# Fourth query weights split behind step 1's outputs and loaded one place earlier, with another cut of the cached keys and values

## The chip, the cores and the metric

The kernel runs on the 8 cores of one Trainium2 chip, one sequence to a core, without communication. Its time is the device time of the slowest core, in microseconds (us); the median of 3 runs is given. The engines of a core are TensorE (PE: MATMUL, with its weight loads as PEld), VectorE (DVE), ScalarE (ACT), GpSimd (POOL) and SyncE (SP), which only issues transfers here; a core has 16 DMA engines.

## The reference

```python
x = x + einsum('bij,bkj->bik', x, weight[adapter_ids])          # x: (8, 128, 512)
q = rope(rmsnorm(x @ Wq.T) * q_norm_w)                          # 32 heads of 128
k = rope(rmsnorm(x @ Wk.T) * k_norm_w); v = x @ Wv.T            # 8 groups of 128
k_all = concat([k_cache[block_table], k]); v_all = concat([v_cache[block_table], v])
scores = q @ k_all.T / sqrt(128), masked with -1e30 beyond the sequence's cached length
x = x + softmax(scores) @ v_all @ Wo.T                          # 512 cached + 128 new keys
```

All data are float32. Four query heads share a group's keys and values.

## The kernel before

A core works on 128 positions in eight groups (four query heads, one key and one value head each). Products that need more than one pass are made of a rounded high part and a low part (value minus high part), so that each weight tile is copied once by ACT (the high part) and subtracted once by DVE or POOL (the low part).

`run_steps` (L79) calls `step(n)` on every engine for n from -1 to 8. In step n, TensorE makes the scores of group n, projects keys, values and queries of group m = n + 1, and for group p = n - 1 turns the probabilities, multiplies them by the values and ends with `project_out(p)` (L1286 to L1300): 12 matmuls of 512 columns, 4 with `wo_lo`, 4 with `wo_hi`, and 4 with `oT_lo`. The query weights of groups 0 to 2 are used whole in float32 (NATIVE = 3); from group 3 on TensorE reads `w_hi` and `w_lo`, made one step ahead: `wq_high(m + 1, c)` for the four chunks c on ACT (L562), `wq_low` for chunks 0 and 1 on DVE (L820) and for chunks 2 and 3 on POOL (L399).

Each engine runs its own program in order and waits on semaphores. What the change and the prediction touch:

- SP (L312 to L361) issues the weight loads. `load_w(g)` loads group g's key and value columns (512 KB, L322) and then its query columns (1024 KB, L323) into slot g % 2; for g from 2 to 4 it first waits until group g - 2's queries are projected. `load_wo(g)` loads the output weights (1024 KB, L330) and waits, for g from 2 on, for `project_out(g - 2)`. The order is w1, w2, wo0, wo1, w3, w4, wo2, then the cached keys of groups 4 to 7 written to memory and read back in turned form (L352, L354, which wait for four gathers), w5, wo3, w6, and so on.
- POOL gathers the pages of the cache by indirect transfers of 128 rows: four for cache part 0 (`gather_kv(0, ...)`, at the start), four for part 1 and four for the keys of groups 4 to 7 (`gather_kt`). These are placed between its arithmetic in `first_rotations`, `first_scores` and steps 1 and 2. Part 0 holds the keys of groups 0 and 1 and the values of group 0 (1536 bytes to a row), part 1 the keys of groups 2 and 3 and the values of groups 1 to 7 (4608 bytes). `kv_loaded[part]` must have all four gathers of a part before any reader starts: `turn_cached_keys(m)` on TensorE (L1261) and `cached_v_high(n)` on POOL (L451), which in step 1 reads the values of group 1.
- At the end of POOL's step 1 stand `rope_sum_q(2, 0)`, `inverse_rms_q(2)`, `cached_v_low(1)`, `wo_low(0, 2)`, `wo_low(0, 3)`, two `normalise`, `wq_low(3, 2)` and `wq_low(3, 3)`.
- At the end of ACT's step 1 stand `wq_high(3, 0)`, which waits for group 3's query weights, then `outputs_high(0)` (the high part of the attention output, without which `project_out(0)` can't start), the high parts of group 2's keys and queries, `exponent(1, 3)` and `wq_high(3, 1)` to `wq_high(3, 3)`. Step 2 begins on ACT with `wo_high(1, 0)`, which waits for `project_out(0)` and for wo1.

Of the kernel before, what the change touches and what calls it, by code (L numbers as in the profile page):

```python
# [18 lines left out]
HEADS, GROUPS, DIM = 32, 8, 128  # L19
# [4 lines left out]
HC = HID // P  # L24
# [15 lines left out]


KT_FROM = 4
KV_PARTS = (((0, 2), (0, 1)), ((2, KT_FROM), (1, GROUPS)))


def kv_width(part):
    return sum((b - a) * DIM for a, b in KV_PARTS[part])


def key_columns(g):  # L50

    part = next(i for i, ((_, end), _) in enumerate(KV_PARTS) if g < end)
    at = (g - KV_PARTS[part][0][0]) * DIM
    return part, slice(at, at + DIM)


def value_columns(g):

    part = next(i for i, (_, (_, end)) in enumerate(KV_PARTS) if g < end)
    keys, values = KV_PARTS[part]  # L60
# [23 lines left out]
def adapter_paged_attention(nc, x_t, ints, adapter_w_t, qkv_w_t, out_w_t, q_norm_w, k_norm_w, kv_cache0, kv_cache1, kt_cache,  # L84
                            inv_freq, kt_turned, out):
    with ExitStack() as ctx:
# [224 lines left out]
        @block.sync  # L311
        def _(sp):  # L312
            def load_w(g):
                s = g % 2
                if 2 <= g < NATIVE + 2:

                    sp.wait_ge(q_done, Q_PIECES * (g - 1))
                elif g >= NATIVE + 2:
                    sp.wait_ge(kv_done, g - 1)
                    sp.wait_ge(wq_lo_dve, wq_dve_before(g - 1))  # L320
                    sp.wait_ge(wq_lo_pool, wq_pool_before(g - 1))
                sp.dma_start(w_raw[:, s, :, QW:], qkv_w_t[g, :, :, QW:]).then_inc(wkv_loaded[s], 16)  # L322
                sp.dma_start(w_raw[:, s, :, 0:QW], qkv_w_t[g, :, :, 0:QW]).then_inc(wq_loaded[s], 16)  # L323

            def load_wo(g):
                s = g % 2
                if g >= 2:

                    sp.wait_ge(out_done, g - 1)
                sp.dma_start(wo_raw[:, s, :, :], out_w_t[g]).then_inc(wo_loaded[s], 16)  # L330

            sp.dma_start(ints_sb[:, :], ints).then_inc(ints_loaded, 16)
            sp.dma_start(rows[:, HALF + DIM:], k_norm_w.partition_broadcast(1)).then_inc(rows_loaded, 16)
            sp.dma_start(xT[:, :, :], x_t).then_inc(x_loaded, 16)


            sp.wait_ge(adapter_loaded[0], 16)
            sp.dma_start(w_raw[:, 0, :, QW // 2:QW], qkv_w_t[0, :, :, QW // 2:QW]).then_inc(wq_loaded[0], 16)

            sp.wait_ge(wq_loaded[0], 16)  # L340
            load_w(1)
            load_w(2)
            load_wo(0)
            load_wo(1)

            for g in range(3, GROUPS + 3):
                if g - 3 >= 2:
                    load_wo(g - 3)
                if g == KT_AHEAD:

                    sp.wait_ge(kt_gathered, 16 * CC)
                    sp.dma_start(kt_turned.rearrange("(c p i) k -> p c (i k)", c=CC, p=P), kt_rows).then_inc(kt_stored, 16)  # L352
                    sp.wait_ge(kt_stored, 16)
                    sp.dma_start(kt_raw[:, :, :], kt_turned.rearrange("(i d) k -> d i k", d=DIM)).then_inc(kt_loaded, 16)  # L354
                if g < GROUPS:
                    load_w(g)
            for j in range(2):

                half = slice(j * HID // 2, (j + 1) * HID // 2)
                sp.wait_ge(out_ready, j + 1)  # L360
                sp.dma_start(out[:, half], out_sb[:, half]).then_inc(stored, 16)  # L361
            sp.wait_ge(stored, 32)

        @block.gpsimd
        def _(pool):
# [17 lines left out]
            def gather_kv(part, chunks):  # L383
                for c in chunks:
                    pool.indirect_dma_start(kv_raw[part][:, c, :], None, kv_caches[part],
                                            bass.IndirectOffsetOnAxis(ap=kv_at[:, c:c + 1], axis=0)
                                            ).then_inc(kv_loaded[part], 16)

            def gather_kt(n, spot):

                counts = [(step, i, count) for step, spots in KT_GATHERS.items() for i, count in enumerate(spots)]
                first = sum(count for step, i, count in counts if (step, i) < (n, spot))
                here = sum(count for step, i, count in counts if (step, i) == (n, spot))
                for i in range(first, first + here):
                    pool.indirect_dma_start(kt_rows[:, i, :], None, kt_cache,
                                            bass.IndirectOffsetOnAxis(ap=kv_at[:, i:i + 1], axis=0)
                                            ).then_inc(kt_gathered, 16)
# [11 lines left out]
            def normalise(n, h):  # L409
                pool.wait_ge(inv_done, QPG * n + h + 1)  # L410
                row = probs[:, n % 2, h, :]
                pool.tensor_scalar(row, row, row_inv[:, n % 2, h:h + 1], 1.0, ALU.mult, ALU.mult).then_inc(normed, 1)  # L412
# [29 lines left out]
            def inverse_rms_q(m, i=0):  # L442

                _, a, b = q_banks(m)[i]
                inverse_rms(m, slice(a, b), q_squared, Q_PIECES * m + b // HPP, q_turns(m) + i, q_mean_done, q_rstd_done)
# [21 lines left out]
            def first_rotations():  # L467
                inverse_rms_k(0)
                inverse_rms_q(0, 0)
                cached_v_high(0)  # L470
                gather_kv(1, range(0, 1))
                inverse_rms_q(0, 1)
                gather_kv(1, range(1, 2))
                cached_v_low(0)

            def first_scores():

                normalise(0, 0)
                inverse_rms_k(1)
                gather_kv(1, range(2, 3))  # L480
                normalise(0, 1)
                rope_sum_k(1)
                normalise(0, 2)
                gather_kv(1, range(3, CC))
                inverse_rms_q(1, 0)
                gather_kt(0, 0)
                normalise(0, 3)
                rope_sum_q(1, 1)
                inverse_rms_q(1, 1)
                gather_kt(0, 1)  # L490

            def last_scores():

# [63 lines left out]
        def _(act):  # L557
# [135 lines left out]
            def step(n, cur, prev, nxt):  # L693
                m, p = n + 1, n - 1
                w = m + 1 < GROUPS
                if m == 0:
                    first_rotations()
                    return
                if n == 0:
                    first_scores()  # L700
                    return
                if n == LAST:
                    last_scores()
                    return
                if n == GROUPS:
                    last_values()
                    return
                if prev and n > 1:
                    wo_high(p, 0)
                    wo_high(p, 1)  # L710
                if cur:
                    exponent(n, 0)
                if nxt:
                    square_k(m)
                if prev:
                    probs_high(p, 0)
                    probs_high(p, 1)
                    if n == 1:
                        queries_high(1, 1)
                    else:  # L720
                        wo_high(p, 2)
                if nxt:
                    square_q(m, 0)
                if cur:
                    exponent(n, 1)
                if prev:
                    probs_high(p, 2)
                    if n > 1:
                        wo_high(p, 3)
                if cur:  # L730
                    exponent(n, 2)
                if nxt:
                    square_q(m, 1)
                if n == 1:

                    wo_high(p, 0)
                if prev:
                    probs_high(p, 3)
                if n == 1:
                    wo_high(p, 1)  # L740
                if prev:
                    probs_high(p, 4)
                if n == 1:
                    wo_high(p, 2)
                    wo_high(p, 3)
                if w and m > 0:
                    wq_high(m + 1, 0)
                if prev:
                    outputs_high(p)
                if nxt:  # L750
                    cached_keys_high(m)
                    new_keys_high(m)
                    queries_high(m, 0)
                if cur:
                    exponent(n, 3)
                if w:
                    for c in range(1, HC):
                        wq_high(m + 1, c)

            run_steps(step)  # L760
# [659 lines left out]
NATIVE = 3  # L1420
WQ_DVE = 2

KT_GATHERS = {0: (1, 1), 1: (0, 1), 2: (0, 1)}
KT_AHEAD = 5
Y_HALF = HC // 2 * SEQ
WO_DVE = 2
# [53 lines left out]
```

## Time and profile before

| | |
|---|---|
| median of 3 runs | 171.84 us (171.79 to 172.9) |
| the profiled execution | 172.25 us |
| span of its slowest core (core 7) | 170.4 us |
| spans of the 8 cores | 165.1 to 170.4 us |
| busy on core 7 | PE 159.3, PEld 138.6, POOL 130.8, DVE 121.2, ACT 108.6 us |
| DMA | 29.02 MB, mean 170 GB/s |

The span of a core is the time from its first to its last instruction. The profile's page is of core 7; every row below is of core 7 unless it says otherwise. Durations on PE overlap a little, as matmuls are pipelined. In brackets behind an instruction stands the idle time of its engine ahead of it and what ended that. A DMA's "us to landing" is counted from the start of its issue.

### The profile page before, as it was taken

To read this page: it belongs to the slowest core of one execution; us is meant where nothing else is said; L and a number is where in the kernel's file an instruction comes from. 1 tells how busy PE (TensorE), PEld (TensorE's weight loads), DVE (VectorE), ACT (ScalarE), POOL (GpSimd) and SP (SyncE) were. 2 spreads that over 40 slices of the span, in tenths; PEclk is the share of its full clock that TensorE was granted. 3 is DMA by queue.
4 is the path that set the end of the run, shared out by engine and by line. 5 is a ranking of instruction groups with operands and counts; after the bars stand their busy time and mean duration, and the time that the engine had idled before them with its cause. 6 is when DMAs were issued, how large, how long until landed. Compare 5 with 4: busy or idle time off the path is not lost.

```text
span 170.4 us, 2832 instructions; the slowest of 8 cores (165.1 to 170.4 us)
## 1 busy us (share of the span) xinstructions
PE 159.3 (93%) x924; PEld 138.6 (81%) x924; DVE 121.2 (71%) x291; ACT 108.6 (64%) x294; POOL 130.8 (77%) x152
## 2 busy tenths in 40 slices
PE   6999998969964999999999999999999999999991
PEld 2498797858853899989988999899989998987890
DVE  3733785964764588688778878798979997788731
ACT  3223564564726668697678966797778876796530
POOL 6873689894695867999599969999899989993060
PEclk9999899999998799998899889999999999999999
DMA  3989689999999461719999868052005200520001
GB/s 32 318 208 294 166 231 316 335 352 330 309 342 254 132 211 62 246 48 260 260 311 345 258 177 200 0 158 92 0 0 160 90 0 0 171 83 0 0 0 62
DMA packets 12868, 29.02 MB, mean 170 GB/s; under 512 B 884, under 2 KB 5750, under 8 KB 11830
## 3 DMA queue, kind: packets, MB, share of 16 engines
q1 hardware_dynamic: 10706, 22.55, 44.2%
q0 software_dynamic: 1616, 5.77, 11.1%
q10 hardware_dynamic: 532, 0.53, 1.0%
q8 instruction: 7, 0.11, 0.3%
q14 instruction: 7, 0.06, 0.2%
HBM read 27.53 MB, written 1.31 MB: 169 GB/s over the span
## 4 chain that ended last, share of the span: by engine, by line
PE 69%; DMA 26%; ACT 2%; SPq 1%; issue 0%; DVE 0%; DVEq 0%
DMA w_raw<-qkv_w_t 22%; PE ps_late L1173 6%; PE ps_early L1228 5%; PE ps_out L1295 5%; PE ps_out L1299 5%; PE ps_out L1296 5%; PE ps_early L1255 4%; PE ps_early L1248 4%; PE ps_early L1249 4%; PE ps_scores L1124 4%; PE ps_scores L1129 4%; PE ps_scores L1137 4%; PE ps_turn L1228 3%; DMA probs<-adapter_w_t,adapter_at 3%; PE ps_late L1181 3%; PE ps_late L1180 3%
## 5 line engine op out<-in xcount | busy, mean ns | idle before, releaser
L412 POOL TENSOR_SCALAR probs<-probs,row_inv 128x640 f32<-128x640 f32 x32 | 34.0, 1063 | 7.9 <-DVE row_inv L849 7.6
L841 DVE CUSTOM_DVE_ANT_0 probs<-ps_scores,mask,rstd 128x640 f32<-128x640 f32 x28 | 24.7, 881 | 11.8 <-PE ps_scores L1137 11.5
L579 ACT ACTIVATE probs<-probs,lowest 128x640 f32<-128x640 f32 x32 | 26.7, 834 | 9.7 <-DVE lowest L841 9.7
L406 POOL TENSOR_TENSOR wo_lo<-wo_raw,wo_hi 128x512 fp32r<-128x512 f32 x16 | 20.6, 1294 | 13.3 <-ACT wo_hi L574 13.3
L1173 PE MATMUL ps_late<-w_raw,yT 128*128 128x256 f32 x96 | 23.1, 386 | 2.3 <-DMA w_raw<-qkv_w_t 2.2
L1173 PEld LDWEIGHTS ps_late<-w_raw,yT 128*128 128x128 f32 x96 | 17.7, 191 | 4.9 <-DMA w_raw<-qkv_w_t 2.7
L574 ACT ACTIVATE wo_hi<-wo_raw 128x512 fp32r<-128x512 f32 x32 | 19.0, 634 | 4.0 <-PE ps_out L1299 4.0
L853 DVE TENSOR_TENSOR pT_lo<-ps_early,pT_hi 128x512 fp32r<-128x512 f32 x22 | 15.2, 690 | 4.2 <-ACT pT_hi L587 4.2
L1295 PE MATMUL ps_out<-wo_lo,oT_hi 128*128 128x512 f32 x32 | 13.7, 427 | 3.6 <-ACT oT_hi L655 3.6
L827 DVE TENSOR_TENSOR wo_lo<-wo_raw,wo_hi 128x512 fp32r<-128x512 f32 x16 | 14.4, 915 | 1.2 <-ACT wo_hi L574 1.2
L437 POOL TENSOR_TENSOR rstd<-mean_sq,minus_half 128x1 f32<-128x1 f32 (+2 forms) x18 | 13.5, 752 | 1.5
L587 ACT ACTIVATE pT_hi<-ps_early 128x512 fp32r<-128x512 f32 x22 | 13.2, 598 | 2.1 <-PE ps_early L1228 2.1
L401 POOL TENSOR_TENSOR w_lo<-w_raw,w_hi 128x512 fp32r<-128x512 f32 x10 | 14.4, 1458 | 0.0
L1124 PE MATMUL ps_scores<-kT_hi,qT_hi 128*128 128x320 f32 x54 | 14.3, 347 | 0.0
L567 ACT ACTIVATE w_hi<-w_raw 128x512 fp32r<-128x512 f32 x20 | 11.6, 645 | 4.3 <-DMA w_raw<-qkv_w_t 4.3
L592 ACT ACTIVATE squares<-ps_late 128x128 bf16<-128x128 f32 x28 | 7.4, 268 | 10.6 <-PE ps_late L1182 5.8
L1228 PE MATMUL ps_early<-ident,probs 128*128 128x128 f32 x88 | 13.6, 279 | 0.0
L1248 PE MATMUL ps_early<-pT_hi,vc_lo 128*128 128x512 f32 (+1 forms) x32 | 13.3, 415 | 0.0
L1296 PE MATMUL ps_out<-wo_hi,oT_hi 128*128 128x512 f32 x32 | 13.2, 412 | 0.0
L430 POOL TENSOR_TENSOR roped<-term_a,term_b 128x128 f32<-128x128 f32 (+2 forms) x14 | 11.7, 834 | 1.4 <-DVE term_b L875 1.4
L1228 PEld LDWEIGHTS ps_early<-ident,probs 128*128 128x128 f32 x88 | 11.1, 143 | 1.9 <-POOL probs L412 0.2
L1137 PE MATMUL ps_scores<-kT_hi,qT_lo 128*128 128x320 f32 x54 | 12.5, 314 | 0.0
(177 smaller groups left out, 443.5 us busy)
## 6 DMA issues: line engine op xcount, KB each, us to landing
wo_raw<-out_w_t SPq DMA_DIRECT2D x8, 1024.0 KB, 6.2
w_raw<-qkv_w_t SPq DMA_DIRECT2D x7, 1024.0 KB, 12.6
w_raw<-qkv_w_t SPq DMA_DIRECT2D x8, 512.0 KB, 10.0
kt_turned<-kt_raw SPq DMA_DIRECT2D x1, 1024.0 KB, 5.0
w_raw<-qkv_w_t ACTq DMA_DIRECT2D x1, 512.0 KB, 5.9
w_raw<-qkv_w_t POOLq DMA_DIRECT2D x1, 512.0 KB, 7.2
probs<-x_t SPq DMA_DIRECT2D x1, 256.0 KB, 3.7
out<-out_sb SPq DMA_DIRECT2D x2, 128.0 KB, 2.0
```

The lines of the kernel that those rows point to most:

```text
L406: pool.tensor_tensor(wo_lo[:, h, :], wo_raw[:, g % 2, h, :], wo_hi[:, h, :].bitcast(F32), ALU.subtract).then_inc(wo_lo_pool, 1)
L412: pool.tensor_scalar(row, row, row_inv[:, n % 2, h:h + 1], 1.0, ALU.mult, ALU.mult).then_inc(normed, 1)
L574: act.activation(wo_hi[:, h, :], wo_raw[:, g % 2, h, :], ACT.Copy).then_inc(wo_hi_done, 1)
L579: act.activation(row, row, ACT.Exp, bias=lowest[:, n % 2, h:h + 1], scale=-1.0, accum_out=row_sum[:, n % 2, h:h + 1]).then_inc(exp_done, 1)
L841: dve.tensor_tensor_reduce(probs[:, s, h, :].rearrange("p (j k) -> p j k", j=2), score_banks(n, h)[:, :, 0:KHALF], mask[:, :].rearrange("p ...
L1124: pe.matmul(banks[:, j, 0:KHALF], qT_hi[:, h, :], kT_hi[:, keys[j]], start=True, stop=False)
L1137: last = pe.matmul(banks[:, j, 0:KHALF], qT_lo[:, h, :], kT_hi[:, keys[j]], start=False, stop=True)
L1173: last = pe.matmul(psum, yT[:, c, :], w_raw[:, m % 2, c, columns], start=(c == 0), stop=(c == HC - 1))
L1228: last = pe.transpose(turn_bank(p, c)[:, h * SEQ:(h + 1) * SEQ], probs[:, p % 2, h, c * P:(c + 1) * P], ident[:, :])
L1248: pe.matmul(bank_pv, lo, pT_hi[:, c, columns], start=(c == 0), stop=False)
L1295: pe.matmul(ps_out[:, :], oT_hi[:, h, :], wo_lo[:, h, :], start=(p == 0 and h == 0), stop=False)
L1296: pe.matmul(ps_out[:, :], oT_hi[:, h, :], wo_hi[:, h, :], start=False, stop=False)
```

## The change

Three things are changed together.

1. SP loads w3 before wo1: the order becomes w1, w2, wo0, w3, wo1, w4, wo2 and on as before.
2. In ACT's step 1, `wq_high(3, 0)` is no longer ahead of `outputs_high(0)`; all four chunks now stand behind `exponent(1, 3)`. From step 2 on the order is as before.
3. The values of group 1 move to cache part 0 (now 2048 bytes to a row; part 1 has 4096). The second gather of part 1 moves from the end of `first_rotations` into `first_scores`, the third and fourth to later places in it, and the gathers of the turned keys go from two in step 0 and one in step 1 to one and two. The number of gathers and the bytes in all stay the same.

```diff
-KV_PARTS = (((0, 2), (0, 1)), ((2, KT_FROM), (1, GROUPS)))
+KV_PARTS = (((0, 2), (0, 2)), ((2, KT_FROM), (2, GROUPS)))
...
             load_w(1)
             load_w(2)
             load_wo(0)
-            load_wo(1)
-
-            for g in range(3, GROUPS + 3):
-                if g - 3 >= 2:
-                    load_wo(g - 3)
+            load_w(3)
+
+            for g in range(4, GROUPS + 3):
+                load_wo(g - 3)
                 if g == KT_AHEAD:
...
                 cached_v_high(0)
                 gather_kv(1, range(0, 1))
                 inverse_rms_q(0, 1)
-                gather_kv(1, range(1, 2))
                 cached_v_low(0)

             def first_scores():

                 normalise(0, 0)
                 inverse_rms_k(1)
-                gather_kv(1, range(2, 3))
+                gather_kv(1, range(1, 2))
                 normalise(0, 1)
                 rope_sum_k(1)
                 normalise(0, 2)
+                gather_kv(1, range(2, 3))
+                inverse_rms_q(1, 0)
                 gather_kv(1, range(3, CC))
-                inverse_rms_q(1, 0)
-                gather_kt(0, 0)
                 normalise(0, 3)
                 rope_sum_q(1, 1)
                 inverse_rms_q(1, 1)
-                gather_kt(0, 1)
+                gather_kt(0, 0)
...
-                if w and m > 0:
+                if w and n > 1:
                     wq_high(m + 1, 0)
                 if prev:
                     outputs_high(p)
...
                 if w:
-                    for c in range(1, HC):
+                    for c in range(1 if n > 1 else 0, HC):
                         wq_high(m + 1, c)
...
-KT_GATHERS = {0: (1, 1), 1: (0, 1), 2: (0, 1)}
+KT_GATHERS = {0: (1,), 1: (1, 1), 2: (0, 1)}
```

## Rows read from the trace of the kernel before

**Rows 1.** The cores: span and mean granted TensorE clock of each.
```profile
core 3: 169.8 us, clock 0.963
core 6: 170.2 us, clock 0.966
core 7: 170.4 us, clock 0.967
```

**Rows 2.** The chain of waits, core 7: start us, us, what.
```profile
32.59 19.81 DMA w_raw<-qkv_w_t
52.42 0.63 ACT w_hi L567
...
53.38 0.50 PE ps_out L1295
...
57.98 0.29 PE ps_scores L1124 x2
...
72.74 0.24 PE ps_out L1295
...
74.59 0.91 PE ps_out L1299 x4
75.49 0.29 PE ps_scores L1124 x2
```

**Rows 3.** The waits, core 7: us in total, times, longest.
```profile
PE ps_out L1295 <- ACT oT_hi L655: 3.6, 1, 3.6
PE ps_late L1173 <- DMA w_raw<-qkv_w_t: 2.2, 2, 1.7
```

**Rows 4.** Windows, core 7: stretch, its us, PE PEld DVE ACT POOL busy (instructions), PEclk, DMA share, GB/s.
```profile
8.00:13.00 5.00, 5.00 (x34) 4.75 (x34) 1.84 (x9) 1.42 (x2) 3.92 (x5) 1.00 0.94 226
32.00:35.00 3.00, 3.00 (x17) 2.45 (x17) 2.13 (x7) 1.38 (x7) 2.76 (x4) 1.00 1.04 350
53.40:58.00 4.60, 4.60 (x14) 3.65 (x15) 3.35 (x7) 3.71 (x9) 2.11 (x2) 0.63 0.62 180
77.70:85.40 7.70, 7.70 (x52) 7.36 (x52) 5.84 (x15) 5.44 (x17) 5.56 (x7) 0.81 0.96 252
```

**Rows 5.** The timeline of core 7 around the end of step 1.
```profile
38.56 1.99 PE L1173 MATMUL ps_late<-w_raw,yT 128*128 128x256 f32 x8 [1.69 <-DMA w_raw<-qkv_w_t]
49.18 0.60 PE L1278 MATMUL ps_late<-ident,roped 128*128 128x128 f32 x4
50.10 2.48 POOL L406 TENSOR_TENSOR wo_lo<-wo_raw,wo_hi 128x512 fp32r<-128x512 f32 x2
55.41 1.70 ACT L567 ACTIVATE w_hi<-w_raw 128x512 fp32r<-128x512 f32 x3
```

**Rows 6.** DMA issues of w3's queries (32.6) and w5's queries (76.7), by window: KB, us to landing.
```profile
w_raw<-qkv_w_t SPq DMA_DIRECT2D x1, 1024.0 KB, 19.8
w_raw<-qkv_w_t SPq DMA_DIRECT2D x1, 1024.0 KB, 11.4
```

**Rows 7.** The timeline of POOL and SP: the moved gather, part 1's last, and w5's load.
```profile
22.64 1.03 POOL L385 DMA_INDIRECT kv_raw<-kv_cache,kv_at  x1 [0.19 <-issue]
26.96 1.05 POOL L385 DMA_INDIRECT kv_raw<-kv_cache,kv_at  x1 [0.19 <-issue]
30.25 1.22 POOL L385 DMA_INDIRECT kv_raw<-kv_cache,kv_at  x1 [0.17 <-issue]
76.74 2.62 SPq L323 DMA_DIRECT2D w_raw<-qkv_w_t  x1
```

**Rows 8.** The timeline of ACT in step 3.
```profile
88.38 0.63 ACT L567 ACTIVATE w_hi<-w_raw 128x512 fp32r<-128x512 f32 x1
```

**Rows 9.** The timeline of core 3: the wait for part 1, then the pair of step 1.
```profile
44.59 0.62 POOL L456 TENSOR_SCALAR vc_hi<-kv_raw 128x512 fp32r<-128x512 f32 x1 [2.12 <-DMA kv_raw<-kv_cache,kv_at]
49.72 2.48 POOL L406 TENSOR_TENSOR wo_lo<-wo_raw,wo_hi 128x512 fp32r<-128x512 f32 x2
55.88 1.68 PE L1299 MATMUL ps_out<-wo_hi,oT_lo 128*128 128x512 f32 x4
```

## The prediction

> **What bounds the kernel now.** I read the span of each core first, then the chain of waits, then windows and the timeline where the chain leaves TensorE. Cores 7, 6, 3 lie within 0.6 us of each other [rows 1], so an edit must help all of them. In the chain of core 7 [rows 2] TensorE follows itself from 57.98 to the end but for crumbs; ahead of that stands one long transfer, w3's queries, issued at 32.59 and read by ACT at 52.42. Behind it in the same program stand `outputs_high(0)` and then TensorE's `project_out(0)` at 53.38. TensorE had nothing to do for 3.6 us [rows 3]: its last turns end at 49.18 + 0.60 = 49.78 [rows 5]. A second cost hides in the chain: `project_out(0)` runs from 53.38 to 57.98, 4.60 us, and the same twelve matmuls one step later from 72.74 to 75.49, 2.75 us [rows 2]. The window 53.4 to 58.0 has a granted clock of 0.63, thus mostly the 1.2 GHz level, right behind the idle stretch [rows 4]; 1.85 us is lost to it. An earlier wait is the one at 38.56: `project_q(2, 0)` waited 1.69 us for w2's queries [rows 5]; the second of the two waits in [rows 3] is w1's, 0.5 us (2.2 - 1.7).
>
> **Part by part, on core 7.**
>
> *ACT's order.* `outputs_high(0)` no longer waits for w3. Its input is complete before TensorE's turns, so it is done by about 49.8, and the 3.6 us of idleness and its slow clock both lose their cause. What is late next: `project_out(0)` also needs `wo_lo` of heads 2 and 3 from POOL. POOL makes this pair from 50.10 to 52.58 [rows 5] and is busy before it with `cached_v_low(1)`; nothing in the change shortens that. TensorE can therefore run the matmuls of heads 0 and 1 (4 x 0.23 = 0.9 us, a quarter of a microsecond apart as in 74.59 - 72.74 over 8 = 0.23 [rows 2]) from 49.8, head 2 when half of the pair is there (51.34), head 3 at 52.58. Behind 52.58 remain 2 matmuls of 0.23 and the last four, 0.91 [rows 2]: 1.37. It ends at 53.95 instead of 57.98: **4.0 us** gained. That takes the 2.4 GHz level as granted throughout, since TensorE now has pieces of work at 49.8, 51.3 and 52.6, and no hole is above about 1.2 us (52.58 - 51.34). I cannot see that in a row; the bounds are no slow stretch at all (0) and the same one as now (1.85 us).
>
> *ACT behind it.* ACT's share of the step, from `wq_high(3, 0)` at 52.42 to the end of the last three at 55.41 + 1.70 = 57.11 [rows 2, 5], is 4.7 us. It now starts with `outputs_high(0)` at about 49 and ends near 54, with w3 first read near 51.4. w3's queries landed at 32.6 + 19.8 = 52.4 [rows 6] with wo1's 1 MB ahead of them on the queue; at the 350 GB/s of [rows 4] that is 3.0 us, so now 49.4: 2 us in hand. DVE's and POOL's `wq_low(3, ...)` follow and end near 56.7 on POOL (52.58, two `normalise` and the pair of 2.5 us); TensorE wants them in `project_q(3, 0)`, some 4 us into step 2. Cost 0.
>
> *wo1 behind w3.* The bytes ahead of wo1's end are those that were ahead of w3's, so it lands near 52.4. ACT wants it at the start of step 2, near 54. Cost 0, with 1.6 us in hand; w4 keeps its place behind both. SP only issues, and wo1's issue now stands behind the wait of w3 for `project_q(1)`, which ended at 32 while the queue was still busy with w2 and wo0.
>
> *The gathers.* One part 1 gather leaves 22.64 for about the place of 26.96, the next goes there to 30.25, the last goes 2 us further [rows 7]; a gather of turned keys moves behind them. Each carries 0.52 to 0.59 MB, 1.5 to 1.7 us of the queues at 350 GB/s. Ahead of w2's queries this takes away about one gather and the thinner rows of the others (0.2 MB), some 2 us, more than the 1.69 waited. Bounds: nothing gained (0), or all of 1.69. I take all of it, by the rate. Part 1's last gather landed at 30.25 + 11.2 = 41.4 (us to landing as its window gives it) and would land near 43.5; its first reader is now `turn_cached_keys(2)` on TensorE at 48, so that costs nothing. On core 3 POOL's `cached_v_high(1)` waited 2.12 us for part 1 [rows 9]; group 1's values are now in part 0, so that wait goes. POOL issues as many gathers as before (about 1.05 us each [rows 7]); one more stands ahead of `normalise(1, 0)`, which has until step 2.
>
> *Part 0 is wider.* 4 x 64 KB = 0.26 MB more must pass in the stretch from 8 to 17 us, in which the queues are full (0.94 at 226 GB/s [rows 4]): between 0.26/350 = 0.7 and 0.26/226 = 1.2 us of transfer time. w0's second half shares the queues there and w1 is issued behind it, and w1's queries were already 0.5 us late on core 7. Bounds for TensorE: 0 and 1.2; I take 0.6, since w0 shares the queues with only part of the extra bytes. This delay is partly swallowed where w2's wait was: the net early gain is 1.69 - 0.6 = **1.1 us**.
>
> *Sum.* 4.0 + 1.1 = 5.1, span 170.4 - 5.1 = 165.3. Core 6 has the same shape and a span only 0.2 below. Core 3: POOL's pair ends at 52.20, plus 1.37 is 53.57, against 55.88 + 1.68 = 57.56 [rows 9], 4.0; with up to 2.1 from the removed wait, less 0.4 early, 5.7, span 164.1. So the slowest is again near **165.3**. The profiled execution took 172.25 with a span of 170.4, 1.85 around it; it stands 0.41 above the median of 171.84. 165.3 + 1.85 - 0.41 = **166.7 us**.
>
> **The rivals.**
>
> A. *The slow clock stays.* TensorE's work between 49.8 and 52.6 is thin and the clock still falls to 1.2 GHz. For it: core 7's fell after a hole of 3.6 us, and 1.4 us in 2.8 are still idle. Against: no single hole is half as long. Price 1.85: 168.6.
>
> B. *More of the 0.81 clock.* In the window 77.7 to 85.4 the granted clock is 0.81 with TensorE busy all along [rows 4], which is neither of the two levels; 7.7 x 0.19 = 1.5 us lost. A kernel without the hole may earn one or two more such stretches: 168.2 to 169.7. The Trainium skill (TensorE: Matmul & The Clock Gate, Seeing it yourself) has a peak-current limiter that takes a die to 13/16 of the clock when three or more of its cores run dense matmuls, and holds it while the load lasts. By it a gap filled on every core speaks for longer slow stretches, and this case's 0.81 is that value; but the profile has long stretches at 1.00 under the same load, so it doesn't hold here throughout.
>
> C. *Given back in step 3.* w5's queries are issued at 76.74, land 11.4 us later at 88.1, and ACT reads them at 88.38, ahead of `outputs_high(2)` [rows 6 to 8]: 0.25 us in hand. They hang on the turned keys' gathers, store and load ahead of them on SP, all of which move with POOL and TensorE of step 2. If these transfers don't come 5 us earlier because w4, wo1 and wo2 are still on the queues, ACT waits there as it did in step 1. Price 1 to 3 us: 167.7 to 169.7.
>
> D. *Little gain.* w3 is not earlier on the queue, as the displaced gathers take its room, and ACT waits at `wq_high(3, 0)` ahead of `wo_high(1, 0)` and `exponent(2, 0)` instead: the hole moves to step 2. Together with a w2 no earlier, 2 to 3 us are left: 169 to 170.5.
>
> E. *Slower.* wo1 is the last of the three loads and ACT's first instruction of step 2 waits for it, with `exponent(2, 0)`, `square_k(3)` and `probs_high(1, 0)` behind, and TensorE behind these. It has to land about 1 us after 54 to be felt, and the kernel is slower than before only if it lands beyond 60, over 1% slower beyond 62: 173.5. For it: under the old order a load of this size took 19.8 us to land [rows 6]. Against: the byte count above, which puts it at 52.4.
>
> **The numbers.** Forecast 166.7 (its own range 165.2 to 168.2) 0.55; A 0.12; B 0.12; C 0.11; D 0.06; E 0.04. Below lies the case of w2's whole gain, no price for part 0 and a second slow stretch gone: 165.0. The range 165.0 to 169.8 leaves out E, most of D and the tails of the rest. About 1% (1.7 us) is what a measurement of this kernel can tell from no change. Faster by over 1% means below 170.1: the forecast, A, B, C and half of D, less a margin, 0.88; within 1% 0.08; slower 0.04.
>
> **What would show it.** Step by step in the profile after: ACT's `oT_hi` for group 0 directly behind the last values' matmul; TensorE's wait in `project_out(0)` ended by POOL's `wo_lo`, about 1.5 us in all; `project_out(0)` in about 4 us from its first matmul and at 1.00 of the clock; w3's queries landed by 50 and wo1's by 53; no wait for w_raw on `project_q(2, 0)`; no POOL wait for part 1 on core 3; `project_out(7)` some 5 us earlier. The prediction is wrong if the wait for w2 stays, if the clock falls around 54, if a wait for w_raw stands in step 3, or if the stretches at 0.81 grow.

## The result, and the profile after

| | before | after |
|---|---|---|
| median | 172.12 us of 4 (171.79 to 172.9) | 168.56 us of 4 (166.47 to 169.99) |
| the profiled execution | 172.25 us | 169.26 us |
| its slowest core | core 7, 170.4 us | core 5, 167.5 us |
| core 7 in it | 170.4 us | 164.3 us |

The ratio after to before is **0.9705 [0.9614, 0.9797]**, 5.1 us of 172. The forecast was 166.7 against 171.84, which is 5.1 too. The ratio leaves out executions more than 1.5% above the quickest of the same kernel, of the four after the profiled one (169.26 us) and that of 169.99, so it lies below the medians' quotient (0.979, which is 3.6 us). The slowest cores of the two that are left took 166.0 and 164.7 us, where 165.3 was forecast; 167.5, the slowest core of the profile below, is more than either.

The page of the profile after (of core 5): span, busy times, the granted clock in 40 slices (9 is full speed), and the chain of waits by engine.
```profile
span 167.5 us, 2832 instructions; the slowest of 8 cores (163.2 to 167.5 us)
PE 157.3 (94%) x924; PEld 136.2 (81%) x924; DVE 122.9 (73%) x291; ACT 108.7 (65%) x294; POOL 131.1 (78%) x152
PEclk9999999699999999999999999999999999999999
PE 67%; DMA 17%; POOL 7%; ACT 3%; DVE 2%; issue 1%; SPq 0%; DVEq 0%
```

The cores of the kernel after: span and mean granted clock.
```profile
core 3: 166.2 us, clock 0.988
...
core 5: 167.5 us, clock 0.989
core 6: 163.4 us, clock 1.000
core 7: 164.3 us, clock 1.000
```

Where cores 3, 6 and 7 lay within 0.6 us of each other [rows 1], core 5 now stands 3 to 4 us above most others, and core 3 is the next. Core 7 is compared with core 7 first, since the forecast was worked out on it; then comes core 5.

Core 7 after, waits (us in total, times, longest).
```profile
ACT w_hi L565 <- DMA w_raw<-qkv_w_t: 1.6, 1, 1.6
PE ps_out L1293 <- POOL wo_lo L405: 1.3, 2, 0.8
PE ps_late L1171 <- DMA w_raw<-qkv_w_t: 1.2, 2, 1.0
PE ps_out L1293 <- ACT oT_hi L653: 0.3, 1, 0.3
```

Core 7 after, timeline (start, us, instruction, and in brackets the idle time ahead of it with what ended it).
```profile
27.73 1.99 PE L1171 MATMUL ps_late<-w_raw,yT 128*128 128x256 f32 x8 [1.04 <-DMA w_raw<-qkv_w_t]
33.72 1.03 SPq L323 DMA_DIRECT2D w_raw<-qkv_w_t  x1
37.79 1.89 PE L1171 MATMUL ps_late<-w_raw,yT 128*128 128x256 f32 x8
47.68 0.66 ACT L653 ACTIVATE oT_hi<-ps_early 128x256 fp32r<-128x256 f32 x2 [0.44 <-PE ps_early L1253]
49.23 2.53 POOL L405 TENSOR_TENSOR wo_lo<-wo_raw,wo_hi 128x512 fp32r<-128x512 f32 x2
50.36 2.20 ACT L565 ACTIVATE w_hi<-w_raw 128x512 fp32r<-128x512 f32 x4
50.66 0.47 PE L1293 MATMUL ps_out<-wo_lo,oT_hi 128*128 128x512 f32 x1 [0.81 <-POOL wo_lo L405]
51.82 0.50 PE L1293 MATMUL ps_out<-wo_lo,oT_hi 128*128 128x512 f32 x1 [0.45 <-POOL wo_lo L405]
53.31 0.45 PE L1122 MATMUL ps_scores<-kT_hi,qT_hi 128*128 128x320 f32 x2
...
84.62 0.63 ACT L565 ACTIVATE w_hi<-w_raw 128x512 fp32r<-128x512 f32 x1 [1.61 <-DMA w_raw<-qkv_w_t]
```

Core 7 after, the DMA issues at 33.72 and 34.79 (w3's queries, wo1): KB, us to landing.
```profile
w_raw<-qkv_w_t SPq DMA_DIRECT2D x1, 1024.0 KB, 15.8
wo_raw<-out_w_t SPq DMA_DIRECT2D x1, 1024.0 KB, 17.7
```

Core 7 after, the window of `project_out(0)`, columns as in [rows 4].
```profile
48.70:53.30 4.60, 3.33 (x15) 2.16 (x13) 4.19 (x9) 3.85 (x9) 4.60 (x4) 1.00 0.98 299
```

**Core 7.** ACT makes `oT_hi` at 47.68, right behind the last values' matmul; the 3.6 us of [rows 3] are gone. What ends TensorE's waits in `project_out(0)` is POOL's pair, 0.81 and 0.45 us. Step 2's scores start at 53.31 instead of 57.98 [rows 2]: 4.7 us of the core's 6.1. The window of those matmuls has a granted clock of 1.00 where [rows 4] has 0.63. w3's queries land at 33.72 + 15.8 = 49.5, ahead of ACT's read at 50.36; wo1 lands at 34.79 + 17.7 = 52.5. `project_q(2, 0)`, which waited 1.69 us [rows 5], starts at 37.79 with no wait. The rest of the 6.1 us, 1.4, comes later, where no row shows a gain by the change: core 7 of the kernel before has two stretches at 0.81 behind 58 us, around the one of [rows 4] (0.85 granted over the 10 us from 76) and later (0.84 over the 9 us from 94), about 2.9 us lost in all, and no core of the kernel after has one. Part of these 2.9 us is lost again elsewhere.

Core 5 after, waits.
```profile
PE ps_late L1171 <- DMA w_raw<-qkv_w_t: 3.5, 2, 3.1
```

Its timeline, the matmuls behind that wait.
```profile
30.05 3.34 PE L1171 MATMUL ps_late<-w_raw,yT 128*128 128x256 f32 x8 [3.13 <-DMA w_raw<-qkv_w_t]
```

Two windows of it.
```profile
26.00:30.00 4.00, 0.93 (x7) 0.66 (x5) 1.84 (x7) 1.46 (x5) 3.05 (x7) 1.00 0.99 305
30.00:34.00 4.00, 3.95 (x12) 3.33 (x13) 0.00 (x0) 0.57 (x4) 1.79 (x2) 0.57 1.00 342
```

The DMA issue of w1's queries on it, at 18.33: KB, us to landing.
```profile
w_raw<-qkv_w_t SPq DMA_DIRECT2D x1, 1024.0 KB, 11.7
```

**Core 5.** The slowest core now has its hole one stage earlier. w1's queries, 1 MB issued at 18.33, took 11.7 us to land; on core 7 the same load, issued at 18.58, took 9.1. TensorE stood 3.13 us, and the clock granted behind it fell to 0.57 in the mean of 4 us (the 1.2 GHz level for most of it): the eight matmuls took 3.34 us instead of the 1.99 of core 7. That is about 2 us of waiting and 1.4 to 1.7 us of slow clock more than on core 7.

**Core 3.** The second slowest, at 166.2 us, has nothing of this: w1's queries took 6.3 us on it, the least of the eight, and TensorE didn't wait for them. Its hole lies ahead of the first projections (timeline):
```profile
15.39 5.38 PE L1171 MATMUL ps_late<-w_raw,yT 128*128 128x256 f32 x16 [2.36 <-ACT yT L663]
```
On cores 1, 2, 4, 5 and 6 the same sixteen matmuls take 3.69 us, at the full clock; here it was 0.68 over the 5.4 us from 15.4.

### The profile page after: what moved, and what is told of

Its sections match the earlier page's. It is cut to its first block, busy times and chain, and to the rows that moved or that the text cites. A ratio compares the mean times of both kernels' runs of the same rounds, so it can differ in the third digit from the quotient of the medians.

```text
span 167.5 us, 2832 instructions; the slowest of 8 cores (163.2 to 167.5 us)
## 1 busy us (share of the span) xinstructions
PE 157.3 (94%) x924; PEld 136.2 (81%) x924; DVE 122.9 (73%) x291; ACT 108.7 (65%) x294; POOL 131.1 (78%) x152
## 4 chain that ended last, share of the span: by engine, by line
PE 67%; DMA 17%; POOL 7%; ACT 3%; DVE 2%; issue 1%; SPq 0%; DVEq 0%
DMA w_raw<-qkv_w_t 13%; PE ps_late L1171 7%; PE ps_early L1226 5%; PE ps_early L1253 4%; PE ps_out L1297 4%; PE ps_early L1246 4%; PE ps_early L1247 4%; PE ps_out L1293 4%; PE ps_out L1294 4%; PE ps_scores L1127 4%; PE ps_scores L1122 4%; PE ps_scores L1135 4%; PE ps_turn L1226 3%; DMA probs<-adapter_w_t,adapter_at 3%; PE ps_late L1180 3%; PE ps_late L1179 3%
## 5 line engine op out<-in xcount | busy, mean ns | idle before, releaser
L1171 PE MATMUL ps_late<-w_raw,yT 128*128 128x256 f32 x96 | 24.1, 398 | 3.6 <-DMA w_raw<-qkv_w_t 3.5
L1171 PEld LDWEIGHTS ps_late<-w_raw,yT 128*128 128x128 f32 x96 | 18.3, 197 | 6.5 <-DMA w_raw<-qkv_w_t 4.0
L825 DVE TENSOR_TENSOR wo_lo<-wo_raw,wo_hi 128x512 fp32r<-128x512 f32 x16 | 15.3, 969 | 1.2 <-ACT wo_hi L572 1.2
L400 POOL TENSOR_TENSOR w_lo<-w_raw,w_hi 128x512 fp32r<-128x512 f32 x10 | 14.9, 1505 | 0.0
L429 POOL TENSOR_TENSOR roped<-term_a,term_b 128x128 f32<-128x128 f32 (+2 forms) x14 | 11.7, 837 | 1.1 <-DVE term_b L873 1.1
L1294 PE MATMUL ps_out<-wo_hi,oT_hi 128*128 128x512 f32 x32 | 12.5, 392 | 0.0
L1253 PE MATMUL ps_early<-pT_lo,vc_hi 128*128 128x512 f32 (+1 forms) x32 | 12.3, 386 | 0.0
L1127 PE MATMUL ps_scores<-kT_lo,qT_hi 128*128 128x320 f32 x54 | 12.3, 308 | 0.0
```

The lines of the kernel that those rows point to most:

```text
L1127: pe.matmul(banks[:, j, 0:KHALF], qT_hi[:, h, :], kT_lo[:, keys[j]], start=False, stop=False)
L1171: last = pe.matmul(psum, yT[:, c, :], w_raw[:, m % 2, c, columns], start=(c == 0), stop=(c == HC - 1))
L1294: pe.matmul(ps_out[:, :], oT_hi[:, h, :], wo_hi[:, h, :], start=False, stop=False)
```

## The experiments

In this section "typical core" is the median of the spans of all cores in all executions that the ratio goes by, and "slowest core" the median of the largest span of each. Kernels run on the same chip have the same kernel before beside them: first chip 172.83 us (typical core 169.1, slowest 170.85), second 171.55 (167.8, 169.8), third 172.6 (167.9, 169.65). Line numbers shift by one or two between the kernels.

My theory, as forecast: ACT's and SP's orders bring 4.0 us by themselves, the gathers 1.1 more. The rivals: the gathers bring nothing, or all three only work together.

### The change once more

No edit. 

> The changed kernel again, as the yardstick for the others of this call. Theory S (all three parts do what the sum says, and only the slowest core was taken too low): ratio to before 0.965 to 0.975; one core in some executions has a wait for w1's queries above 2 us and then a stretch at 1.2 GHz. Rival W (the wider part 0 costs more than the gathers' new places bring): the same ratio here, but orders_only below is faster. Also looked at: whether the granted clock of 0.81 that every core of before showed is again absent (all cores at 0.98 to 1.00), or was a matter of the chip.

Measured: ratio 0.9708 [0.9659, 0.9756]; typical core 163.8 (169.1 before), slowest 166.2 (170.85). In the profile all clocks are 0.990 or more. The slowest core is core 7 this time. Its chain (start, us, what):
```profile
18.53 10.97 DMA w_raw<-qkv_w_t
29.55 2.99 PE ps_late L1171 x8
```
and the same matmuls in its timeline:
```profile
29.55 2.99 PE L1171 MATMUL ps_late<-w_raw,yT 128*128 128x256 f32 x8 [1.88 <-DMA w_raw<-qkv_w_t]
```
The same load of w1's queries was in time on other cores: on core 6 it took 7.2 us. But on core 5 (165.8 us) it landed later than on core 7, as it was issued at 20.18 and not at 18.53:
```profile
29.81 1.99 PE L1171 MATMUL ps_late<-w_raw,yT 128*128 128x256 f32 x8 [1.59 <-DMA w_raw<-qkv_w_t]
```
There the clock stayed at 1.00; on core 7 it fell behind the wait, and the same eight matmuls took 1.0 us more. So in both profiles of the changed kernel the core that sets the time is one that waits for w1 and then has a slow clock, and it isn't always the same one: core 5 in the first, core 7 here. A late w1 alone isn't enough.

### The two orders without the gathers

```diff
             load_wo(0)
-            load_wo(1)
-
-            for g in range(3, GROUPS + 3):
-                if g - 3 >= 2:
-                    load_wo(g - 3)
+            load_w(3)
+
+            for g in range(4, GROUPS + 3):
+                load_wo(g - 3)
...
-                if w and m > 0:
+                if w and n > 1:
                     wq_high(m + 1, 0)
...
-                    for c in range(1, HC):
+                    for c in range(1 if n > 1 else 0, HC):
                         wq_high(m + 1, c)
```
(this against the kernel before.) 

> Parts 1 and 2 alone (w3 ahead of wo1, the first chunk of w3 split behind the outputs); cache parts and gathers as before. Theory S: project_out(0) ends 4.0 us earlier than before on core 7, the wait for w2's queries (1 to 2.5 us on four cores) stays: 1.1 us slower than the whole change, ratio to before 0.973 to 0.982. Rival W: as fast as the whole change or faster, ratio 0.960 to 0.970, with w1's queries landing 0.5 to 1.2 us earlier than in the whole change.

Measured: 0.9906 [0.9871, 0.9942], 1.6 us instead of the 4.0 of my sum, and outside both ranges that I had given. Typical core 165.9, so 3.2 us better; slowest 169.5, only 1.3 better. Its slowest core, core 5 (170.9 us): its wait,
```profile
PE ps_late L1172 <- DMA w_raw<-qkv_w_t: 3.6, 1, 3.6
```
its timeline,
```profile
41.98 3.78 PE L1172 MATMUL ps_late<-w_raw,yT 128*128 128x256 f32 x8 [3.57 <-DMA w_raw<-qkv_w_t]
```
and two windows, columns as in [rows 4].
```profile
36.00:42.00 6.00, 2.43 (x19) 1.96 (x17) 2.89 (x7) 2.56 (x8) 5.23 (x9) 0.93 1.01 324
42.00:48.00 6.00, 6.00 (x17) 4.89 (x18) 1.34 (x5) 1.50 (x7) 0.35 (x2) 0.50 1.00 337
```
The wait for w3 is gone and the one for w2's queries decides: 3.57 us, then 6 us at 0.50 of the clock. The row to compare is [rows 5], where this wait was 1.69 us on core 7 with no slow clock behind it (core 2 of that trace had 2.50 us and one). Here cores 1, 3, 5 and 7 waited 2.4, 3.0, 3.6 and 2.5 us, cores 0, 2, 4 and 6 not at all; the first four have spans of 166.7 to 170.9, the others 162.6 to 165.2. Half of the cores got all of the forecast gain, or nearly, and the slowest didn't.

### The gathers without the orders

```diff
-KV_PARTS = (((0, 2), (0, 1)), ((2, KT_FROM), (1, GROUPS)))
+KV_PARTS = (((0, 2), (0, 2)), ((2, KT_FROM), (2, GROUPS)))
...
-KT_GATHERS = {0: (1, 1), 1: (0, 1), 2: (0, 1)}
+KT_GATHERS = {0: (1,), 1: (1, 1), 2: (0, 1)}
```
and the moves of the `gather_kv` and `gather_kt` calls as in the change. 

> Part 3 alone (group 1's values in part 0, gathers moved); SP's and ACT's orders as before. Theory S: the wait for w2's queries goes, but w3 lands with the same bytes ahead of it, so that ACT's wait for w3 grows by what was gained: ratio 0.995 to 1.005. Rival (the early gain is worth something by itself): ratio 0.988 to 0.993. Rival W: w1 is late by up to 1.2 us and nothing is regained: ratio 1.005 to 1.01.

Measured: 0.9993 [0.9959, 1.0027]; typical core 169.05, slowest 170.75, both as before. The wait for w2 was gone on all eight cores, as the forecast had it (what waits for query weights are left, 1.4 us or less, are for w1), but the time was not. Core 2, waits:
```profile
ACT w_hi L566 <- DMA w_raw<-qkv_w_t: 7.4, 1, 7.4
...
PE ps_out L1294 <- ACT oT_hi L654: 6.6, 1, 6.6
```
ACT waited 3.8 to 7.4 us for w3 on the eight cores and TensorE 3.2 to 6.6 behind it, against 3.6 in [rows 3]. What TensorE gained at w2 it stood still for at w3. w3 was no earlier for TensorE's being early: `project_out(0)`, which waits for ACT behind w3, began at 51.6 to 55.5 us on the eight cores, where it had begun at 50.8 to 54.1. It was rather later, by 1.5 us in the mean; that the gathers moved behind w2 stand ahead of w3 instead would explain it, but is not shown.

### One order at a time

ACT's alone (the last two pieces of the diff above): 

> Part 2 alone (ACT splits w3's first chunk behind the outputs and the exponent); SP loads wo1 ahead of w3 as before. Theory S: project_out(0) is no longer behind w3, which lands near 52.4 while ACT wants it near 51.4, so ACT waits about 1 us with wo_high(1, 0) and exponent(2, 0) behind: within 1 us of orders_only, ratio 0.975 to 0.987. Rival (the load's place is what brings the gain): ACT's wait moves to step 2 whole, ratio above 0.99.

Measured: 0.9913 [0.9877, 0.9949]; typical core 166.9, slowest 169.4. That is the ratio of the rival, and not for its reason: TensorE never waited for ACT in `project_out(0)`, but it waited 0.4 to 3.1 us for w2 on six cores, which I had left out of the range. Core 6, timeline:
```profile
40.24 1.99 PE L1173 MATMUL ps_late<-w_raw,yT 128*128 128x256 f32 x8 [3.03 <-DMA w_raw<-qkv_w_t]
```

SP's alone (the first piece): 

> Part 1 alone: SP loads w3 ahead of wo1; ACT's first chunk of w3 stays ahead of the outputs. w3 lands about 3 us earlier, near 49.4, so that ACT's wait for it shrinks from 3 to 5 us to 0 to 2: where the wait for w2 is short project_out(0) gains 3 us, and the wait for w2 stays as in orders_only (ratio 0.991): ratio 0.988 to 0.997. Rival: w3 is no earlier (the gathers take its room), ratio 0.998 to 1.003.

Measured: 0.989 [0.9822, 0.9957]; typical core 164.15, slowest 168.1. ACT's wait for w3, still ahead of `outputs_high(0)`, was 0 to 1.8 us. The wait that remains, core 2 (span 169.4):
```profile
PE ps_late L1172 <- DMA w_raw<-qkv_w_t: 3.8, 2, 3.6
```
Each of the two orders takes the hole at w3 away nearly alone, one by landing the weights before they are read, the other by reading them where nobody waits (ACT then still waits up to 2.7 us, behind the outputs). Their gains don't add: 0.9913, 0.989, and 0.9906 for both.

### The kernel before once more, on the second chip

> The kernel before, for a trace from the same call as the next three. If the stretches at a granted clock of 0.81 belong to the kernel before, they are here again (4 to 15 us per core, in 6 of 8 cores); if they belong to the chip or the occasion, every stretch here is at 1.00 or 0.50. Expected: the latter, since gathers_only, which keeps the hole at the end of step 1, shows none. Wait for w3 on ACT 3 to 5 us on most cores; w1's issue on SP near 17 and w1's queries within 10 us of it.

Measured in one execution: 171.23 us, spans 165.7 to 169.4. ACT waited 1.2 to 5.0 us for w3, and behind that the clock fell on five cores (0, 2, 3, 5, 6); on cores 1 and 4 it fell behind the wait for w2 (3.1 and 2.4 us). No core has a stretch at 0.81. So those of [rows 4] belonged to that execution or chip and are not in every execution of this kernel.

### Which half of the gathers' part: the width

The change with the parts of before; the calls stay where the change puts them.
```diff
-KV_PARTS = (((0, 2), (0, 2)), ((2, KT_FROM), (2, GROUPS)))
+KV_PARTS = (((0, 2), (0, 1)), ((2, KT_FROM), (1, GROUPS)))
```


> The changed kernel with group 1's values back in part 1 (rows of 1536 and 4608 bytes), the gathers at their new places. Theory S2 (the new places of the gathers remove the wait for w2; the wider part 0 costs 0.6 us at w1 on the slowest core): w1's queries land 0.5 to 1 us earlier, but POOL's first split of the values waits for part 1's last gather until about 44 and holds up the query sums behind it: project_out(0) later by 1 to 3 us; ratio to before 0.975 to 0.985. Rival W2 (the width costs more than it brings): ratio 0.960 to 0.970.

Measured: 0.9687 [0.9632, 0.9742]; typical core 163.3, slowest 164.6 (before 167.8 and 169.8). All of the gain is there without the wider part 0; the ratio lies in the range of the rival, that the width costs more than it brings, but within the intervals of the change itself. POOL waited for part 1 on one core alone, 0.6 us, where [rows 9] had 2.12: I had expected `project_out(0)` to be 1 to 3 us later by such a wait, which was wrong. Waits for w1's queries were 1.5 us or less, against 3.1 and 1.9 in the change's two profiles.

The reverse, the two orders and the wide part 0 with the gathers at their old places:
```diff
-KV_PARTS = (((0, 2), (0, 1)), ((2, KT_FROM), (1, GROUPS)))
+KV_PARTS = (((0, 2), (0, 2)), ((2, KT_FROM), (2, GROUPS)))
```
(against the kernel with the two orders.) 

> orders_only (parts 1 and 2) with the wide part 0 but all gathers at their old places. It separates the two halves of part 3: if the gathers' places remove the wait for w2 (narrow_part0 says so), this is no better than orders_only, ratio 0.988 to 0.998, with waits for w2 of 2 to 3.6 us on some cores. If the width does it, ratio 0.968 to 0.980.

Measured: 0.9888 [0.9834, 0.9943], the same as the two orders alone within the intervals; typical core 163.9, slowest 167.15. By the ratio it is the places of the gathers that count and not the width. The waits say so too, on one side: in all eight profiles with the gathers at their new places, three of them with the narrow part 0, no core waits for w2. On the other side they don't: the profile of this run has waits for w2 of 0.65 and 0.5 us on two cores and none on the rest, where I expected 2 to 3.6. It was the quickest of the executions that the ratio goes by, 167.3 us against 168.5 to 169.5, and what held the others up is not on record.

### POOL's pair earlier

In step 1, against the change:
```diff
-                    cached_v_low(n)
                     if n == 1:
                         for h in range(WO_DVE, QPG):
                             wo_low(0, h)
+                    cached_v_low(n)
```


> The changed kernel with POOL's wo_low(0, 2) and wo_low(0, 3) put ahead of cached_v_low(1) in step 1. Theory S2: TensorE's two waits in project_out(0) (0.8 and 0.5 us) end on POOL's pair, so it now ends 1.0 to 1.4 us earlier, and all behind it with it: ratio to before 0.962 to 0.967. Rival: something else holds that spot (the outputs' high part, or out_done for ACT), and less than 0.4 us is gained.

Measured: 0.9725 [0.9666, 0.9784], where 0.962 to 0.967 was expected; typical core 162.5, slowest 164.6. On core 1, timeline:
```profile
46.76 2.78 POOL L405 TENSOR_TENSOR wo_lo<-wo_raw,wo_hi 128x512 fp32r<-128x512 f32 x2
...
49.59 0.50 PE L1293 MATMUL ps_out<-wo_lo,oT_hi 128*128 128x512 f32 x1 [0.44 <-POOL wo_lo L405]
...
51.09 0.46 PE L1122 MATMUL ps_scores<-kT_hi,qT_hi 128*128 128x320 f32 x2
```
TensorE's wait for the pair falls from 1.3 us in two to 0.4 in one. On core 3, though, the next transfer is late (timeline):
```profile
83.64 0.63 ACT L565 ACTIVATE w_hi<-w_raw 128x512 fp32r<-128x512 f32 x1 [2.67 <-DMA w_raw<-qkv_w_t]
```
and TensorE waits behind it (waits):
```profile
PE ps_out L1293 <- ACT oT_hi L653: 1.3, 1, 1.3
```
That is w5 in step 3, read at 88.38 without a wait in [rows 8]. Part of what comes earlier is given back there. The ratio, which goes by the slowest core, didn't move; in the profile that core, core 5, waited 1.5 us for part 0's gathers and had a slow clock behind it.

### w1 earlier

```diff
-            sp.wait_ge(wq_loaded[0], 16)
             load_w(1)
```
(against the change.) 

> The changed kernel without SP's wait for w0's second half ahead of w1's issue: w1 is on the queue from about 9 us on, behind w0. Theory S2 (the slowest core is the one in which w1's queries come late, 1.6 to 3.5 us, in two of them with a stretch at 1.2 GHz behind it): w1's queries land 1.5 to 3 us earlier, no TensorE wait for w_raw in step 0, the slowest core drops to 164 to 165: ratio 0.955 to 0.963. Rival (the queues are full all through, so w1 comes no earlier and now takes room from the gathers of part 0): turn_cached_keys(0) and w0 later, ratio 0.970 to 0.980.

Measured: 0.9744 [0.9684, 0.9805], where 0.955 to 0.963 was expected; typical core 164.3, slowest 165.3. No core waits for w1 any more, and the cores of the profile lie within 1.9 us of each other. But core 0 (165.3 us), waits:
```profile
POOL vc_hi L454 <- DMA kv_raw<-kv_cache,kv_at: 2.1, 1, 2.1
...
PE ps_turn L1267 <- DMA kv_raw<-kv_cache,kv_at: 1.4, 1, 1.4
```
Five cores wait 0.7 to 1.4 us for part 0's gathers on TensorE: what w1 gained by standing earlier, the gathers behind it lost. Against the kernel before on its chip the slowest core gains 4.5 us (4.65 in the repeat of the change) and the typical one 3.5 (5.3).

### The edits joined

The narrow part 0 with POOL's pair first: 

> The changed kernel with both: group 1's values in part 1 as before, and POOL's wo_low(0, 2), wo_low(0, 3) ahead of cached_v_low(1). narrow_part0 was no slower than the change (0.9687 against 0.9708), and pool_pair_first took the typical core from 163.5 to 162.2 us while its slowest cores hid it. If both add up: typical core 161.5 to 162.5, ratio to before 0.955 to 0.966. If a late wait for part 1's gathers on POOL eats it: ratio 0.967 or more.

Measured: 0.9715 [0.9639, 0.979], where 0.955 to 0.966 was expected; typical core 162.55, slowest 164.4. The wait of POOL that I had named as the rival isn't there either: no core waits for a gather. The slowest core of the profile, core 5 (167.5 us), has the hole of core 3 above, 2.96 us ahead of the first projections, and the sixteen matmuls behind it take 6.45 us.

The same with w1 earlier: 

> narrow_pair, and w1 issued without SP's wait for w0's second half. In early_w1 w1's queries came in time on every core but part 0's gathers came late (TensorE waited 0.7 to 1.4 us at the turn of the cached keys on five cores). Part 0 is a quarter smaller here: if the bytes ahead of the gathers decide, that wait halves and the slowest core drops to 163, ratio 0.952 to 0.962; if the place on the queues decides, the wait stays and the ratio is 0.965 to 0.975.

Measured: 0.9707 [0.9642, 0.9772]; typical core 163.25, slowest 164.7, with the eight spans of its profile between 162.7 and 163.4. TensorE still waits for the gathers of the narrow part 0, 0.2 to 1.1 us on six cores, where it was 0.7 to 1.4 on five with the wide one. The ratio is in the range that I had given for the place on the queue deciding; the waits, which did shrink, leave it open how much the bytes do. No variant beats the change by more than the intervals: 0.9687 to 0.9744 against 0.9705 and 0.9708, on three chips.

## Why the prediction held, and where its sum did not

**The total** held: 5.1 us forecast, 5.1 measured by the ratio, 5.0 in the repeat (typical core 5.3, slowest 4.65). By the medians of all executions it is less, 3.6 and 4.6. The time in us, 168.56, is above the 166.7 of the forecast and within its range; of the single executions two, 166.47 and 167.85, are near it. That it agrees to a tenth is luck: on core 7, on which the sum was made, its terms came to 4.7 and not 5.1, and the core that is slowest after has another loss than the sum has.

**ACT's order, on core 7.** The steps came as told: `oT_hi` behind the last values, TensorE's wait ended by POOL's `wo_lo` at 1.3 us in all (told: about 1.5), clock 1.00, step 2's scores at 53.3. The forecast was 53.95 less 1.1, 52.85; POOL's pair ended at 51.76 and not near 51.5, and the matmuls behind it needed 1.55 us instead of 1.37. `project_out(0)` began 1.1 us ahead of the 49.8 of the forecast and took 4.6 us where about 4 was told.

**w3 and wo1.** Told 49.4 and 52.4, measured 49.5 and 52.5. Counting the bytes ahead at the rate of [rows 4] worked for both on core 7.

**The gathers and w1.** w2's wait went, as told. w1's rose from 0.5 to 1.0 us, but the matmuls behind it, which start at 27.73 after, had started at 26.60:
```profile
26.60 1.99 PE L1173 MATMUL ps_late<-w_raw,yT 128*128 128x256 f32 x8 [0.48 <-DMA w_raw<-qkv_w_t]
```
That is 1.1 us later, told 0.6. POOL's pair, which ends the next wait, began at 49.23 instead of 50.10: a net early gain of 0.9 us, told 1.1. The orders then brought 3.8, told 4.0.

**The step that failed is the split of the sum**, 4.0 us for the orders and 1.1 for the gathers. Measured apart they are 1.6 and 0.1 (nothing, within its interval); together 5.0 us. Two things were mis-sized. First, the term of w2's wait was read on core 7 alone, 1.69 us and no slow clock. On other cores of the same trace it was 0 to 2.5 us, and ACT's wait for w3 mostly the shorter the longer that was: 1.9 us on core 2, with 2.5 for w2, and 4.5 to 4.7 on cores 0, 1 and 3, with 0.5 or less (core 5, with none and 3.1, and core 6, with 1.1 and 5.0, don't fit). In the second trace of the kernel before it is plainer: 1.2 and 1.5 us where w2 was waited for 3.1 and 2.4, and 3.6 to 5.0 on the six others, with 0.7 or less. The two waits stood in a row up to one landing, w3's. With the second removed, the time is set by the core with the longest first one, up to 3.6 us and 1.2 GHz behind it. Second, the gathers' gain was added as if it stood by itself; without the orders it went whole into the wait for w3. The whole came out near because both holes were taken away together, so that it no longer mattered which of the two a core had. This reading rests on the waits of both half kernels and on their two ratios; that w3 doesn't land earlier when TensorE is early was seen in the gathers' kernel.

**ACT's order and SP's order** were costed together and never against each other; each does nearly all of it alone.

**The wider part 0** was priced at 0.6 us and with a gain on core 3 of up to 2.1. Neither is to be measured: the change without it stands at 0.9687, the orders with it at 0.9888 against 0.9906. The wait of [rows 9] goes already when the places change; but it is absent in the profiles of the two orders and of SP's order too, so no run ties it to the gathers alone.

**The slowest core.** I expected core 7 and core 6 to remain level at 165.3. Core 7 came to 164.3, core 6 to 163.4, and the slowest was core 5 at 167.5 by w1's late landing. The price I gave w1 (0 to 1.2 us) was too small for the worst core: 3.1 us and a stretch at 1.2 GHz, in the repeat 1.9 us and one. The hole ahead of the first projections (core 3, 2.36 us) stands in no term of the sum.

**The rivals.** A did not come: the thin stretch with waits of 0.81 and 0.45 us has a granted clock of 1.00. B did not come in any later trace. The rule of the Trainium skill that stood beside it (TensorE: Matmul & The Clock Gate, Seeing it yourself), a die held at 13/16 under three or more cores of dense matmul, isn't borne out by the profile after: eight cores with TensorE busy 94% of their spans or more have clocks of 0.988 to 1.000, and what is lacking to 1 on cores 3 and 5 is in the stretches at 0.5. Low clocks do stand on record elsewhere: in fifteen executions of 182 to 188 us, eight of the kernel before and seven of edited ones, two or four cores have mean clocks of 0.82 to 0.86, mostly two neighbours of a die while its other two are at 0.93 or more. So the value of the rule is real, but neither does every execution under this load have it nor does it take a whole die each time. C came in small: ACT waited 1.61 us for w5 in step 3, and TensorE 0.3 behind it; told 1 to 3. A wait for w_raw in step 3 was one of the forecast's own signs of being wrong, and on core 7 it was there. With POOL's pair earlier TensorE's part of it grew to 1.3. D and E did not come: wo1 was not waited for on core 7, and on core 0 it was 1.1 us late for ACT (span of that core 164.1).

**Open.** Why the same early load of 1 MB takes 6.3 to 11.7 us on different cores, and why the clock falls behind a wait on one core and not on another, stays open; issuing the load earlier only moved the delay to the gathers. What makes the hole ahead of the first projections on core 3 was not looked into. Whether the narrow part 0 is better than the change (slowest core 164.6 and 166.2, on different chips) was not compared on one chip.

## What to carry to other kernels

When a core waits for two transfers in a row and the second doesn't land earlier for the first wait's going, removing the first alone pays nothing (0.9993 here), and removing the second alone leaves the slowest core with the first (0.9906); count both as one stretch up to the last landing, and take them out together (0.9708). In a kernel whose time is that of its slowest core, read every wait of the sum on all cores: what remained after this change was the longest copy of the next wait, with the slow clock behind it, and not the one on the core that was looked at. And if two edits each remove the same hole, try them apart before giving them a price each.

## What the runs showed of the hardware

- The same 1 MB load at the same place of the same program, issued within 0.3 us, landed 9.1 us later on core 7 and 11.7 on core 5; over all eight cores of that execution it took 6.3 to 11.7 us. In the repeat it took 7.2 on core 6 and 11.0 on core 7, issued 1.1 us later there.
- TensorE's granted clock fell to the 1.2 GHz level behind waits of 3.1 and 3.6 us in otherwise thin stretches (0.93 us of work in 4, 2.43 in 6), for 3.4 and some 6 us: such a hole cost itself and half as much again to nearly as much again. But the length of the wait alone doesn't tell. The clock also fell behind 1.88 us (core 7 of the repeat) and 2.50 us (core 2 before), and it stayed at 1.00 behind 3.03 us (core 6 of ACT's order alone), 2.42 us (core 5 before, the wait for `oT_hi`), 1.69 us [rows 5] and two of 0.81 and 0.45 us.
- Stretches at 0.81 were there in one trace of the kernel before and in none of the later thirteen, one of them of that same kernel; mean clocks of 0.82 to 0.86 on a pair of cores or two came in fifteen executions, of kernels before and after edits alike. A clock seen in a single execution is not a property of the kernel.
